# Where the value projections and the gates' transpose stand in the second attention layer

### Which function is being tuned?

```python
h = _layernorm(x, axis=-1) * (1 + ca) + sa
q = (h @ Wq.T).reshape(b, n, H, DH).transpose(0, 2, 1, 3)      # H = 8 heads, DH = 128
kv = h @ Wkv.T                                                 # keys and values, 1024 columns each
k = kv[..., :inner].reshape(b, n, H, DH).transpose(0, 2, 1, 3)
v = kv[..., inner:].reshape(b, n, H, DH).transpose(0, 2, 1, 3)
q = _l2norm(q) * q_scale
k = _l2norm(k) * k_scale
...
gates = jax.nn.sigmoid(jnp.einsum('bnd,hd->bhn', h, Wg) + bg[None, :, None])
o = o * gates[..., None]
```

### Which lines change?

Behind which projections the four value tiles are projected goes from the second, fourth, fifth and sixth to the first, third, fifth and sixth, and the gates' transpose goes from behind the first projection to the front of the stage. ScalarE, which walks the same list, copies the first two value tiles out at the new places; VectorE's and GpSimd's programs are the same.

```diff
-V_AFTER = (1, 3, 4, 5)
+V_AFTER = (0, 2, 4, 5)
...
                 first = isinstance(b, int) and b == 0
+                turn_rows(1, qn[:, 1, 0:P], "c_gx", "c_gp", b)
                 if not first:
                     pe.wait_ge(s["h_low"], KE * (B + b) + KE)
                 for u in range(2 * NT):
...
                     project(2 + 2 * (u % 2), (u % 2) * INNER, u // 2, KE * (B + b) + KE if first and u == 0 else None)\
                         .then_inc(s["c_p"], 1)
-                    if u == 0:
-                        turn_rows(1, qn[:, 1, 0:P], "c_gx", "c_gp", b)
                     if u >= 2:
                         qk_T(u - 2)
                     if u in V_AFTER:
```

### What did one profiled run look like?

How to read it: one execution, slowest core, us unless ns; L and a number is a source line. 1 busy time by engine, 2 the same in 40 slices (tenths; PEclk the granted TensorE clock), 3 DMA queues, 4 the chain that set the end, 5 groups by cost and what they waited for, 6 DMA issues and landing times.

```text
span 1060.9 us, 16404 instructions
## 1 busy us (share of the span) xinstructions
PE 970.0 (91%) x5816; PEld 669.5 (63%) x5817; DVE 546.8 (52%) x1422; ACT 371.2 (35%) x673; POOL 227.8 (21%) x203
## 2 busy tenths in 40 slices
PE   6778999999999998799889989988999999999996
PEld 4234665556555655587777777877777655566664
DVE  2653666366636663354755565574565454243332
ACT  2245313631353135234643542463464221111110
POOL 4041100110011000003303401420330005345552
PEclk9879999999999999899999999999999999999998
DMA  7990900090009000420000000000030763322220
GB/s 218 205 242 9 120 1 3 7 113 0 2 11 108 1 3 1 159 89 1 2 1 1 20 0 0 0 20 0 0 139 2 262 234 91 109 63 79 77 64 10
DMA packets 49387, 65.42 MB, mean 62 GB/s; under 512 B 11166, under 2 KB 41765, under 8 KB 48823
## 3 DMA queue, kind: packets, MB, share of 16 engines
q1 hardware_dynamic: 45260, 56.38, 22.9%
q0 software_dynamic: 4080, 8.42, 2.6%
HBM read 42.88 MB, written 11.87 MB: 52 GB/s over the span
## 4 chain that ended last, share of the span: by engine, by line
PE 74%; DVE 10%; issue 6%; ACT 5%; POOL 2%; DMA 1%; DVEq 0%; SPq 0%; POOLq 0%; ACTq 0%
PE ps L1366 15%; PE ps L1697 8%; PE ps L1379 8%; PE ps L1874 7%; PE ps L1792 5%; PE ps L1891 4%; PE ps L1468 4%; PE ps L1448 3%; PE ps L1493 3%; PE ps L1680 2%; PE ps L1757 2%; DVE ssq L1100 2%; PE ps L1426 2%; PE ps L1339 1%; DVE arena L1110 1%
## 5 line engine op out<-in xcount | busy, mean ns | idle before, releaser
L949 DVE TENSOR_REDUCE arena<-ps 128x1 f32<-128x512 f32 (+3 forms) x256 | 120.2, 488 | 65.9 <-PE ps L1450 64.4
L1697 PE MATMUL ps<-arena_parts,gates_bc_parts 128*128 128x512 f32 x384 | 108.4, 404 | 4.2 <-DVE arena L1110 3.8
L532 POOL TENSOR_TENSOR rnorm<-ssq,minus_half 128x8 f32<-128x8 f32 x32 | 52.7, 1647 | 251.9 <-DVE ssq L1103 251.9
L646 ACT ACTIVATE arena<-ps 128x1280 f32<-128x1280 f32 x64 | 77.6, 1235 | 75.3 <-PE ps L1495 74.9
L1366 PE MATMUL ps<-arena_parts,gates_bc_parts 128*128 128x512 f32 x256 | 87.0, 430 | 2.2 <-ACT arena_parts L596 1.9
L1448 PE MATMUL ps<-arena 99*128 99x512 bf16 (+3 forms) x256 | 80.6, 326 | 6.6 <-DVE arena L949 5.6
L1697 PEld LDWEIGHTS ps<-arena_parts,gates_bc_parts 128*128 128x128 f32 x384 | 69.3, 188 | 23.4 <-DVE arena L1110 9.3
L1874 PE MATMUL ps<-arena,gates_bc 128*128 x184 | 82.9, 593 | 0.5 <-ACT gates_bc L805 0.5
L1379 PE MATMUL ps<-WA,arena 128*128 128x256 f32 x256 | 73.4, 397 | 0.0
L1493 PE MATMUL ps<-arena 102*128 102x512 bf16 (+3 forms) x256 | 60.9, 307 | 11.4 <-ACT arena L646 5.8
L856 DVE SCALAR_TENSOR_TENSOR utmp<-ps,gates_bc 128x256 f32<-128x256 f32 x64 | 26.8, 419 | 85.7 <-PE ps L1792 53.4
(11 more groups left out here) (216 smaller groups left out, 1917.4 us busy)
## 6 DMA issues: line engine op xcount, KB each, us to landing
arena<-arena SPq DMA_DIRECT2D x96, 128.0 KB, 6.2
arena<-in_gu SPq DMA_DIRECT2D x8, 1024.0 KB, 13.8
WA<-in_dn SPq DMA_DIRECT2D x8, 512.0 KB, 12.3
routed_rows<-arena SPq DMA_DIRECT2D x23, 129.0 KB, 4.0
gates_bc<-routed_rows SPq DMA_DIRECT2D x23, 129.0 KB, 2.1
x_all<-in_x SPq DMA_DIRECT2D x4, 512.0 KB, 7.9
arena<-in_wkv SPq DMA_DIRECT2D x1, 2048.0 KB, 9.6
gates_bc<-mod_rows_kept SPq DMA_DIRECT2D x1, 2048.0 KB
```

The costliest lines, as they stand in the source:

```text
L532: gp.tensor_tensor(rnorm[:, u % 2, :], ssq[:, u % 2, :], minus_half[:, :], ALU.pow)\
L646: ac.activation(probs[:, h % 8, :], banks(3 * (h % 2), 3)[:, 0:KM], ACT.Exp, scale=float(D0) ** -0.5).then_inc(s["a_exp"], 1)
L949: v.reduce_max(rowmax[:, h:h + 1, qt], ps[:, banks_of[u % len(banks_of)], 0:(qt + 1) * P], AX_X)\
L1697: last = mm(ps[:, bank + half, :], h[:, c, t * P:(t + 1) * P], w[:, c, col + half * 512:col + half * 512 + 512], start=(i == 0), stop=(i = ...
```

### How fast was the old version?

| what | before |
|---|---|
| time, median of 3 runs | 1061.81 us (1060.86 to 1063.34) |
| the profiled execution | 1062.71 us, span 1060.9 us |
| TensorE matmul busy | 970.0 us (91%) |
| VectorE busy | 546.8 us (52%) |
| ScalarE busy | 371.2 us (35%) |
| GpSimd busy | 227.8 us (21%) |
| projections of this stage (L1697), TensorE | 108.4 + 59.5 us, 576 matmuls |
| chain that ended last | PE 74%, DVE 10%, ACT 5%, POOL 2% |

### Faster or slower?

Change in run time: +3.4%.

The changed kernel takes 1097.84 us (median, 1096.62 to 1099.52) against 1061.81 us before: the ratio is 1.0345, 95% interval 1.0326 to 1.0363, or 36.0 us slower. That is 12.8 us more than forecast, and above the range.

A forecast was written before the change was run, and what follows sets the result against it. TensorE was taken to set the pace, stopping only where a query projection waits for its PSUM buffer to be normalised. 1061.8 + 22.2 (lost cover) + 0.9 (gates' bank) = 1084.9 us; forecast 1085 us, range 1081 to 1092.

The forecast's parts named there:

- The query's release hangs on the key projection: Next query projection waits until VectorE, after summing the key's squares, normalises the query: 3.69 us from key to query projection.
- A value projection moved ahead of the key projection is lost as cover: Both gaps per sequence lose a value projection of 2.78 us as cover: 2 x 2.78 x 4 sequences = 22.2 us.
- the gates' bank: First sequence: the value projection needs the bank of the gates' transpose, which VectorE reads late; about 0.9 us more.
- The clock behind the gaps: TensorE's granted clock might drop behind new gaps of up to 3.7 us, costing up to 3.5 us each; not summed.
- the known drop: Profile before: TensorE's granted clock was 0.50 over 7 us after an idle stretch of 6.1 us.
- a drop in some of the eight: Lower TensorE clock behind some of the eight new gaps, up to 3.5 us each, as risk above the forecast.
- The other side: If the query's own square set the release, the bare 0.91 us would vanish in four sequences: about 1058 us.

### Why was the prediction right in its direction and too low in its size?

The forecast was 1085 us with a range of 1081 to 1092; the time was 1097.84 us. The main cause of the loss is that TensorE now stands idle twice per sequence behind the key projection; about two thirds of the 36 us are the wait itself (23.75 us), one third the lower clock behind it (12.65 us). The first is the time with both gaps filled by thrown-away matmuls, 1085.19 us, less the 1061.44 us of the kernel before beside it; the second is 1097.84 - 1085.19. The traces come close to both: TensorE's waits for the normalised rows and for the gates grew from 3.8 to 26.9 us, and the projections right behind the eight gaps took 12.8 us longer.

**The query's release hangs on the key projection: right.** The prediction said that the next query projection waits for a step that VectorE takes only after the key projection. VectorE's program sums the key's squares before it normalises the query, so 3.7 us pass from the end of the key projection to the next query projection, before and after. With only that order swapped in the first three tiles, and the values left at their new places, the kernel took 1057.77 us. The Trainium skill, page "PSUM — Partial Sum Buffer", section "Engine vs sequencer instructions", calls VectorE's queue a strict first-in, first-out one. The trace agrees: in the first sequence of the changed kernel the query's normalisation (from 480.72) stands right behind the key's maximum (480.55), and in the swapped order it starts 3.49 us ahead of the key's sum (475.21 against 478.70).

**A value projection moved ahead of the key projection is lost as cover: right.** Twice 2.78 us in four sequences, 22.2 us, and 0.9 us for the gates' bank in the first sequence, were summed to 1084.9 us. With the gaps filled by 25 thrown-away matmuls per sequence, which keep the waits and take the clock out of the account, the kernel took 1085.19 us. The wait for the gates showed as 0.84 us. The front place of the transpose by itself changed nothing measurable: 1061.57 us against 1061.44.

**The clock behind the gaps: this step failed.** The prediction argued that the known drop followed 6.1 us of idle time, that the new gaps of up to 3.7 us were shorter, and that "a drop in some of the eight" would cost up to 3.5 us each; it left this out of the sum and gave it only the upper part of the range. The runs showed a drop in all eight places of the profiled execution, after 3.70 us and after 2.84 us alike. From the projection's start to the transposes behind it, 4.2 to 5.3 us passed instead of 2.9, so each drop cost 1.3 to 2.4 us there: less than the 3.5 us allowed for, but in all eight places. The term that belonged in the sum is 1097.84 - 1085.19 = 12.65 us; with it the sum of 1084.9 us comes to 1097.6 us.

The Trainium skill, page "TensorE: Matmul & The Clock Gate", section "What's actually happening", says that the throttled clock is the default and that activity releases it, with two levels, 1.2 and 2.4 GHz. The same page, section "Wait — 56ns, not 53.3ns?", gives 426.7 and 215.7 ns from start to start for 512 columns at the two. The trace agrees on the levels: matmuls with 512 columns started every 0.43 us behind the gaps and every 0.23 us elsewhere, with mean granted clocks of 0.57 and 0.68 over the stretches of 4 to 5 us behind them and 1.00 later. The 0.43 us are the page's figure; the 0.23 us are longer than its 215.7 ns, and for this kernel the measured ones count.

**The other side:** a release set by the query's own square would have given about 1058 us. It was not so in this kernel; made so by hand in VectorE's program, it gave 1057.77 us. That the two are so close is partly luck: the 1058 us counted only the 0.9 us bare in each sequence, while the kernel made by hand also waits 0.84 us for the gates and 0.9 us in three short waits, and where it gained that back is not shown.

### What carries over to other kernels?

Before work is moved to another place in one engine's program, read from the chain which operation really releases the next wait, and on which side of that operation the moved work then stands: cover placed ahead of it was lost in full here, and the order of the engine that releases may be the better thing to change. A bare wait of some 3 us on TensorE is priced as the wait plus the slower matmuls that may stand behind it, here 12.65 us on 23.75. Where such a gap can't be avoided, thrown-away matmuls in it won back that part.

### What did the runs show of the hardware that was not expected?

A gap of 2.84 us was followed by a lower granted clock in all four sequences of the changed kernel's profile, and with the gap ahead of it filled in three of four: the same idle time did not always have the same effect. A still shorter wait shows the same. Near the end of this stage in the first sequence, TensorE waits 2.04 to 2.06 us in the profile of every kernel here. Over the 4.2 us that follow, the mean granted clock was 1.00 in the kernel before, in the changed kernel and with both gaps filled, but 0.59 with the transpose alone moved, 0.60 with only the first gap filled and 0.61 with VectorE's order swapped. So a wait of 2 us is not always free of this cost either. What tells the gaps that went unpunished from the others stays open. Nor does the clock always fall within the gap: behind the first one of the changed kernel the first four matmuls took 1.20 us, as in the kernel before, and only the four from 483.54 on took 1.91 us.
